# Slot stage: four batches written out, the next batch's scores ahead of the current batch's mix, cross queries from kept turned rows

## Chip, cores and metric

One Trainium2 chip, one core. The metric is the device time of one execution in microseconds (us). TensorE multiplies matrices, VectorE and ScalarE work on rows, POOL (GpSimd) does elementwise work on the side, SP issues loads. In rows of the profile they are PE (PEld: its weight loads), DVE, ACT, POOL and SP.

## The reference, cut to what matters

The kernel computes a small language tower in five stages on 4 sequences of 512 rows with 256 columns: a token stage, a scan stage, a slot stage, a convolution stage and an expert stage. The change is in the slot stage. For every batch `b`, with `xn` the normalised rows of `h`:

```
att  = softmax((slot Wq)(xn Wk)^T / 4) (xn Wv)      # 16 heads x 16 slots = 256 rows of scores
o    = slot + att Wo;   ob = norm(o) * g + b        # 16 slots, one expert each
o2   = o + (silu(ob W1 + b1) * (ob Wg + bg)) W2 + b2
h    = h + softmax((xn cWq)(o2 cWk)^T / 4) (o2 cWv) cWo + c_bo
```

Every slot has an expert of its own, so all of W1, Wg and W2 (16 experts of 1 MB each) are read once.

## The kernel before

`program` runs the stages one after another, with a barrier of all engines between them. In a stage every engine has its own list of instructions; they wait for each other on semaphores, and what stands first in an engine's list goes first. `at` and `need` are such waits.

`slot_stage` (L1056) has three parts.

**Self attention**, a loop over the four batches on each engine (TensorE L1163, ScalarE L1290, VectorE L1370). Ahead of it a setup makes from the slots and the key weights one matrix `md`, so that the scores need no keys: all fourteen small loads are waited for (L1147). One batch on TensorE is: the score in two halves (L1168), the second after the exponent of the first (L1166); the turn of the probabilities (L1174); the mix of the rows with the probabilities (L1180); the value product (L1186); the turn of the next batch's normalised rows (`nm.pe_turn`, L466). VectorE takes the maxima (L1374 to L1380), the statistics of the next batch (`dve_stats`, L436), divides (L1387), normalises the next batch (`dve_apply`, L458) when the mix is done, and sums each head's own block (L1393, L1396). ScalarE takes the exponent (L1295) and copies from the accumulation banks. There is one buffer of normalised rows `xn` and one of turned rows `xT`, both of the helper `Norm` (L417).

Then comes the **join**: output projection (L1193), norm over 64 rows, whose scale and shift are POOL's (L1513, L1515), two turns.

**Expert part**, a loop over four quarters of four experts: the products with W1 and Wg (L1212), the bias sums (L1422), Silu (L1313), the gate product (L1425), a turn (L1217), the down product with W2 (L1223), its turn, the residual (L1431). The weights of one quarter fill the buffers. SP's order for the next quarter is: wait for all four bias sums, load the bias rows (L1135); W1, which waits until two products are done; Wg, which waits for four (both L1139); W2 after the down product (L1142).

**Cross attention** (TensorE L1281): `score` turns the rows of `h` again (`h` is normalised a second time, as the first `xn` is gone), multiplies the blocks of keys with the query weights (L1243) and bias (L1247) and takes the scores (L1255). `mix` makes the slot outputs (L1264), turns the probabilities (L1269) and takes the output (L1277). VectorE makes the blocks (L1448), adds the bias to the scores (L1454), subtracts the maximum (L1459, L1462), divides (L1466, L1468, L1471), adds the residual (L1479). ScalarE takes the exponent (L1330) and copies. POOL adds the output bias to `h` (L1522). The loop has two batches under way.

## Time and profile before

| | us |
|---|---|
| median of 3 runs (lowest, highest) | 2062.16 (2057.24, 2065.3) |
| the profiled execution, device time | 2060.61 |
| its span in the profile | 2058.8 |
| busy in the span: TensorE / weight loads | 1626.3 / 1135.9 |
| busy in the span: VectorE / ScalarE / POOL | 1134.3 / 794.2 / 635.0 |

The profile is one execution. Times in its rows count from the start of the span. A busy TensorE is not TensorE at its peak: its clock is granted at two levels, and the mean is printed as a share of full speed (0.50 is 1.2 GHz, 1.00 is 2.4 GHz). A row of the timeline shows start, length, engine, line of the kernel, operation, tiles and how often; in brackets how long the engine stood idle before and what released it.

### The profile page before, as it was taken

The numbers are of one execution on the slowest core, as the hardware profiler recorded it, in microseconds if no ns is written. First come the engines' busy times: TensorE is split into PE (matmuls) and PEld (weight loads), VectorE is DVE, ScalarE is ACT, GpSimd is POOL, SyncE is SP. The second block draws the span as 40 slices with busy tenths as digits, with TensorE's granted clock in tenths as the row PEclk, the third lists the DMA queues.
The fourth block names the chain that finished last, engine by engine and source line by source line (L and its number), as shares of the span: only waits on it lengthen the run. The fifth ranks groups of instructions, "written<-read, shape, count | busy, mean of one in ns | idle before, by whom it ended". The sixth has DMA issues, their size and how long they took to land. (4 is left out here: it accounts for less than half of the span.)

```text
span 2058.8 us, 23823 instructions
## 1 busy us (share of the span) xinstructions
PE 1626.3 (79%) x7594; PEld 1135.9 (55%) x7594; DVE 1134.3 (55%) x2041; ACT 794.2 (39%) x1352; POOL 635.0 (31%) x574
## 2 busy tenths in 40 slices
PE   6999999985676867877656566586888837999997
PEld 4767676762555656666534322365656524666664
DVE  5787878864889888889923311464334431111111
ACT  4333334313797886887701110132222101222221
POOL 4222222220556656567710100120002132322322
PEclk9999999997798998989957876798999968999999
DMA  3000010000000000000043079108500065111111
GB/s 116 1 14 29 3 38 3 15 0 33 1 1 1 1 1 1 1 1 1 1 166 131 0 272 394 76 0 242 171 1 21 21 240 207 31 31 32 31 31 21
DMA packets 54793, 122.75 MB, mean 60 GB/s; under 512 B 8896, under 2 KB 41536, under 8 KB 46688
## 3 DMA queue, kind: packets, MB, share of 16 engines
q1 hardware_dynamic: 44896, 104.86, 14.4%
q0 software_dynamic: 9792, 16.60, 3.9%
q8 instruction: 52, 0.85, 0.2%
q14 instruction: 53, 0.43, 0.1%
HBM read 91.91 MB, written 29.53 MB: 59 GB/s over the span
## 5 line engine op out<-in xcount | busy, mean ns | idle before, releaser
L883 DVE TENSOR_TENSOR_SCAN s_hs<-s_dA,bank 128x512 f32<-128x512 f32 x256 | 300.1, 1203 | 3.6 <-PE bank L600 1.5
L611 PE MATMUL bank<-ident,s_hs 128*128 128x128 f32 x1024 | 169.4, 292 | 59.6 <-DVE s_hs L883 50.8
L600 PE MATMUL bank<-ident,s_w 128*128 128x128 f32 x1024 | 169.9, 292 | 47.6 <-DVE s_hs L883 32.9
L2071 PE MATMUL bank<-s_w,s_xT 128*128 x468 | 202.1, 568 | 1.7 <-DVE s_hh L2184 1.3
L1000 POOL TENSOR_TENSOR s_w<-s_dtxT,s_bc 128x512 f32<-128x512 f32 x128 | 132.9, 1040 | 160.0 <-PE bank L600 155.4
L742 ACT ACTIVATE s_dA<-s_dt,s_neg_a 128x512 f32<-128x512 f32 x256 | 174.2, 713 | 14.5 <-DVE s_hs L883 14.3
L611 PEld LDWEIGHTS bank<-ident,s_hs 128*128 128x128 f32 x1024 | 125.3, 149 | 83.7 <-DVE s_hs L883 65.5
L600 PEld LDWEIGHTS bank<-ident,s_w 128*128 128x128 f32 x1024 | 127.3, 150 | 79.2 <-DVE s_hs L883 42.2
L39 PE MATMUL bank<-xT,w_in_high 128*128 128x512 f32 x512 | 164.8, 398 | 2.0 <-DVE xT L294 2.0
L1009 POOL TENSOR_TENSOR s_y<-s_y,s_part 128x512 f32<-128x512 f32 x120 | 154.1, 1284 | 12.6 <-ACT s_part L754 12.6
L359 DVE SCALAR_TENSOR_TENSOR acc<-bank,taps,acc 128x511 f32<-128x511 f32 (+2 forms) x192 | 143.1, 746 | 24.5 <-ACT acc L248 20.0
L2183 DVE TENSOR_TENSOR s_hh<-s_s,bank 128x320 f32<-128x320 f32 x39 | 19.1, 489 | 231.2 <-ACT s_s L2119 207.9
L398 POOL TENSOR_TENSOR yg<-yt,sg 128x512 f32<-128x512 f32 x64 | 87.4, 1387 | 157.8 <-DVE yt L281 138.7
L174 PE MATMUL bank<-w_out,yg 128*128 128x256 f32 x512 | 121.8, 399 | 14.5 <-POOL yg L398 14.3
L2071 PEld LDWEIGHTS bank<-s_w,s_xT 128*128 128x128 f32 x468 | 83.2, 191 | 82.4 <-issue 72.1
L174 PEld LDWEIGHTS bank<-w_out,yg 128*128 128x128 f32 x512 | 101.0, 200 | 42.6 <-issue 21.5
L2124 ACT ACTIVATE s_hT<-bank 128x512 f32<-128x512 f32 x39 | 23.3, 597 | 257.0 <-PE bank L2078 257.0
L2087 PE MATMUL bank<-s_w,s_hT 128*128 x468 | 115.2, 388 | 1.1 <-ACT s_hT L2126 1.1
L2218 POOL DMA_INDIRECT out_h<-s_yt,s_xt x39 | 61.8, 1584 | 165.7 <-DVE s_yt L2189 165.7
L39 PEld LDWEIGHTS bank<-xT,w_in_high 128*128 128x128 f32 x512 | 97.0, 189 | 23.9 <-DVE xT L294 2.4
L912 DVE SCALAR_TENSOR_TENSOR s_y<-bank,s_bc,s_y 128x512 f32<-128x512 f32 x120 | 87.9, 732 | 34.5 <-PE bank L611 34.5
L39 PE MATMUL bank<-xT,w_in_low 128*128 128x512 f32 x256 | 100.4, 392 | 0.0
(347 smaller groups left out, 2926.7 us busy)
## 6 DMA issues: line engine op xcount, KB each, us to landing
s_W<-in_s_W SPq DMA_DIRECT2D x32, 1024.0 KB, 15.2
expert_rows<-s_pad SPq DMA_DIRECT2D x8, 2193.0 KB, 20.5
s_Wg<-in_s_Wg SPq DMA_DIRECT2D x16, 1024.0 KB, 18.5
s_w<-in_s_w SPq DMA_DIRECT2D x8, 1408.0 KB, 13.9
s_w<-in_s_w SPq DMA_DIRECT2D x8, 640.0 KB, 15.1
w_in<-in_W_inT SPq DMA_DIRECT2D x4, 1024.0 KB, 6.9
w_out<-in_W_outT SPq DMA_DIRECT2D x4, 512.0 KB, 3.4
s_w_in<-in_s_in SPq DMA_DIRECT2D x2, 1024.0 KB, 5.1
```

The lines of the kernel that those rows point to most:

```text
L39: mm = pe.matmul(out, a, b, start=(start and i == 0), stop=(stop and i == len(terms) - 1))
L174: mm = pe.matmul(bank[PT[j]][:, t * D:(t + 1) * D], yg[:, s % 2, k, (2 * j + t) * P:(2 * j + t + 1) * P], w_out[:, k, :], start=(k == 0), ...
L359: dve.scalar_tensor_tensor(acc[:, m % 2, j:T], pb[:, 0:T - j], taps[:, 4 * m + 3 - j:4 * m + 4 - j], acc[:, m % 2, j:T], ALU.mult, ALU.add ...
L600: mm = pe.transpose(bank[DB[c]][:, t * P:(t + 1) * P], w[:, g % 2, t, c * P:(c + 1) * P], ident[:, :])
L611: mm = pe.transpose(bank[HB[t % 2]][:, c * P:(c + 1) * P], hs[:, g % 2, c, t * P:(t + 1) * P], ident[:, :])
L742: act.activation(dA[:, (g * MI + c) % AHEAD, :], dt[:, b % 2, c, :], ACT.Exp, scale=neg_a[:, c, g % S:g % S + 1]).then_inc(dA_ready, 1)
L883: dve.tensor_tensor_scan(hs[:, g % 2, c, :], dA[:, (g * MI + c) % AHEAD, :], bank[DB[c]][:, :], 0.0, ALU.mult, ALU.add).then_inc(hs_ready, 1)
L912: dve.scalar_tensor_tensor(y[:, b % 2, t, :], state, factor, y[:, b % 2, t, :], ALU.mult, ALU.add).then_inc(y_added, 1)
L1000: pool.tensor_tensor(w[:, g % 2, t, :], dtxT[:, b % 2, t, :], bc[:, b % 2, t, g % S:g % S + 1].broadcast_to([P, INNER]), ALU.mult).then_in ...
L1009: pool.tensor_tensor(y[:, b % 2, t, :], y[:, b % 2, t, :], part[:, t // 2, :], ALU.add).then_inc(part_added, 1)
L2071: mm = pe.matmul(bank[bk][:, 0:c1 - c0], xT[:, i % 3, k, :], w13[:, bass.ds(expert[i], 1), k, c0:c1].rearrange("p o c -> p (o c)"), start= ...
L2087: mm = pe.matmul(bank[6][:, 0:D], hT[0:w, c, :], w2[0:w, bass.ds(expert[i], 1), c, :].rearrange("p o c -> p (o c)"), start=(c == 0), stop= ...
```

## The change

All loops of the stage become straight code. `xn` gets three buffers, `xT` one for each batch. The first five loads get a semaphore of their own. On TensorE the score of batch b+1, both halves in a row, stands between the turn of the probabilities and the mix of batch b, and the turn of batch b+2 between mix and value. In the last batch four query products stand in these places: they multiply the kept turned rows with the query weights, and ScalarE writes the result over `xT` with the bias. So cross attention has no norm, turn, query-weight or bias product; its scores multiply the queries with the key blocks. The tiles of cross attention have two buffers each, in the weight buffers that the experts have left, and the maximum reads the scores from the banks. SP's order in the expert part becomes W1, Wg, bias, W2. Scale and shift of the join go from POOL to VectorE, and POOL's output bias goes into the self part. The weights cWq come unturned. The diff is cut; left out are renamings, `at` written as `need` or `wait_ge`, and bodies that keep their work.

```diff
-        nm = Norm(ctx, nc, K, "s3n", (bank[0], bank[1]))
...
+        st, mv, ve, rstd, spare = sb("st", [P, B, TT, 6]), sb("mv", [P, B, TT, 2]), sb("ve", [P, B, TT]), sb("rstd", [P, B, TT]), sb("spare", [P, 1])
+        xn, xT = sb("xn", [P, 3, TT, D]), sb("xT", [P, B, KD, T])
+        qT = xT
...
+        pre, ug = xn[:, 0:2, :, :].rearrange("p c t d -> p (c t d)"), xn[:, 2:3, :, :].rearrange("p c t d -> p (c t d)")
+        ugT = prT[:, :, :].rearrange("p t (i s) -> p (t i) s", i=2)
...
+        cd, ce = [by_tile(W1[:, i, 0:1, :]) for i in range(2)], [by_tile(W1[:, i, 1:2, :]) for i in range(2)]
+        cp = [by_tile(Wg[:, i, 0:1, :]) for i in range(2)]
+        cpT = [Wg[:, i, 1:2, :].rearrange("p o (g t) -> p (o g) t", g=2) for i in range(2)]
+        blocks_in = lambda x: x.rearrange("p o (k s) -> p (o k) s", s=HS)
+        kblk, vblk = [blocks_in(W1[:, 2 + i, 0:1, 0:KD * HS]) for i in range(2)], [blocks_in(W1[:, 2 + i, 1:2, 0:KD * HS]) for i in range(2)]
+        vw = [Wg[:, 2 + i, 0:1, 0:2 * D].rearrange("p o (g d) -> p (o g) d", d=D) for i in range(2)]
...
-            start(sp, *nm.sems, s_psum, mx_ready, top_ready, nb_ready, pr_exp, rs_ready, pr_ready, prT_psum, prT_ready, g_psum, g_ready,
...
+            for to, src in ((slotT[:, :, :], a["s3_slotT"]), (wts["dWq"][:, :, :], a["s3_dWq"]), (cols[:, :, :], a["s3_cols"]),
+                            (mask[:, :, :], a["s3_mask"]), (wts["dWkT"][:, :, :], a["s3_dWkT"])):
+                sp.dma_start(to, src).then_inc(first_loaded, 16)
+            for n in ("dWv", "dWo", "cWq", "cWk", "cWv", "cWo"):
+                sp.dma_start(wts[n][:, :, :], a["s3_" + n]).then_inc(loaded, 16)
+            for to, src in ((e_b2[:, :, :], a["s3_b2"]), (rows[:, :, :], a["s3_rows"]), (c_bo[:, :], a["s3_cbo"].broadcast_to([P, D]))):
                 sp.dma_start(to, src).then_inc(loaded, 16)
-            sp.dma_start(mask[:, :, :], a["s3_mask"]).then_inc(loaded, 16)
+
+            def load_bias(q):
+                for g in range(G):
+                    sp.dma_start(e_bias[GW * g:GW * g + B, :], a["s3_bias"][q * G + g:q * G + g + 1, :].broadcast_to([B, 2 * F])).then_inc(bias_loaded, 16)
+
             sp.wait_ge(bias_zero, 1)
-            with sp.Fori(0, NQ) as q:
-
-                at(sp, pre_ready, q * 4)
-                for g in range(G):
-                    sp.dma_start(e_bias[GW * g:GW * g + B, :], a["s3_bias"][bass.ds(q * G + g, 1), :].broadcast_to([B, 2 * F])).then_inc(bias_loaded, 16)
-                for w, name, done, used in ((W1, "s3_W1", W1_loaded, q * 4), (Wg, "s3_Wg", Wg_loaded, q * 4)):
-                    at(sp, u_psum, used - (2 if w is W1 else 0))
+            load_bias(0)
+            for q in range(NQ):
+                for w, name, done, used in ((W1, "s3_W1", W1_loaded, 4 * q - 2), (Wg, "s3_Wg", Wg_loaded, 4 * q)):
+                    need(sp, u_psum, used)
                     for g in range(G):
                         sp.dma_start(w[:, g, :, :], a[name][q * G + g]).then_inc(done, 16)
-                at(sp, y_psum, q)
+                if q:
+                    sp.wait_ge(pre_ready, 4 * q)
+                    load_bias(q)
+                need(sp, y_psum, q)
...
+            def score(b):
+                pe.wait_ge(xT_ready, b + 1)
+                need(pe, pr_exp, 2 * b)
+                for g in range(2):
+                    for k in range(KD):
+                        mm = pe.matmul(bank[2 + g][:, :], md[:, k, g * P:(g + 1) * P], xT[:, b, k, :], start=(k == 0), stop=(k == KD - 1))
+                    mm.then_inc(s_psum, 1)
...
+            def query(b):
+
+                if b % 2 == 0:
+                    pe.wait_ge(xT_ready, B)
+                else:
+                    pe.wait_ge(pr_exp, 2 * B)
+                need(pe, q_ready, KD * (b - 1))
+                for m in range(KD):
+                    for k in range(KD):
+                        mm = pe.matmul(bank[2 * (b % 2) + m][:, :], wts["cWq"][:, k, m * P:(m + 1) * P], xT[:, b, k, :], start=(k == 0), stop=(k == KD - 1))
+                mm.then_inc(q_psum, 1)
...
+            turn(1)
+            pe.wait_ge(setup_dve, 4)
+            score(0)
+            pe.wait_ge(loaded, 16 * 9)
+            for b in range(B):
+                if b == B - 1:
+                    query(0)
+                turn_probs(b)
+                if b + 1 < B:
+                    score(b + 1)
+                else:
+                    query(1)
+                mix_inputs(b)
+                if b + 2 < B:
+                    turn(b + 2)
+                elif b == B - 1:
+                    query(2)
+                value(b)
+            query(3)
...
-                nm.pe_turn(pe, b + AGAIN)
...
+            def cross_score(b):
+                pe.wait_ge(kblk_ready, KD * (b + 1))
+                need(pe, cd_ready, 2 * (b - 1))
                 for q in range(2):
                     for t in range(2):
                         for k in range(KD):
-                            mm = pe.matmul(bank[5 + q][:, t * HS:(t + 1) * HS], nm.xT[:, k, (2 * q + t) * P:(2 * q + t + 1) * P], mb[:, k, :], start=(k == 0), stop=(k == KD - 1))
+                            mm = pe.matmul(bank[2 * (b % 2) + q][:, t * HS:(t + 1) * HS], qT[:, b, k, (2 * q + t) * P:(2 * q + t + 1) * P], kblk[b % 2][:, k, :],
+                                           start=(k == 0), stop=(k == KD - 1))
...
+            def slot_outputs(b):
+                pe.wait_ge(vblk_ready, KD * (b + 1))
+                need(pe, cpT_ready, 2 * b)
                 for g in range(2):
                     for k in range(KD):
-                        mm = pe.matmul(bank[4][:, g * D:(g + 1) * D], vblk[:, k, g * P:(g + 1) * P], wts["cWo"][:, k, :], start=(k == 0), stop=(k == KD - 1))
+                        mm = pe.matmul(bank[4][:, g * D:(g + 1) * D], vblk[b % 2][:, k, g * P:(g + 1) * P], wts["cWo"][:, k, :], start=(k == 0), stop=(k == KD - 1))
...
+            def turn_cross(b):
+                pe.wait_ge(cp_ready, b + 1)
+                pe.wait_ge(vw_ready, b + 1)
...
+            def cross_output(b):
+                pe.wait_ge(cpT_ready, 2 * b + 2)
+                need(pe, h_ready, 2 * b)
...
+            cross_score(0)
+            slot_outputs(0)
+            for b in range(B):
+                if b + 1 < B:
+                    cross_score(b + 1)
+                turn_cross(b)
+                cross_output(b)
+                if b + 1 < B:
+                    slot_outputs(b + 1)
...
+            copy_turned(0)
+            copy_turned(1)
+            exponent(0)
+            for b in range(B):
+                if b == B - 1:
+                    copy_query(0)
+                copy_probs(b)
+                if b + 1 < B:
+                    exponent(b + 1)
+                else:
+                    copy_query(1)
+                copy_mixed(b)
+                if b + 2 < B:
+                    copy_turned(b + 2)
+            copy_query(2)
+            copy_query(3)
...
+            copy_slot_outputs(0)
+            for b in range(B):
+                cross_exponent(b)
+                copy_cross(b)
+                if b + 1 < B:
+                    copy_slot_outputs(b + 1)
...
+            statistics(0)
             dve.memset(e_bias[:, :], 0.0).then_inc(bias_zero, 1)
+            normalise(0)
             dve.memset(hx[:, :, :, :], 0.0).then_inc(bias_zero, 1)
-            nm.dve_stats(dve, 0)
...
+            statistics(1)
...
+            normalise(1)
+            dve.wait_ge(setup_dve, 4)
+            below_max(0)
+            for b in range(B):
+                if b + 2 < B:
+                    statistics(b + 2)
+                divide(b)
+                if b + 2 < B:
+                    normalise(b + 2)
+                if b + 1 < B:
+                    below_max(b + 1)
+                if b:
+                    own_heads(b - 1)
+            own_heads(B - 1)
...
+            dve.tensor_tensor(og[:, :], on[:, :], rows[:, 2, :], ALU.mult).then_inc(join, 1)
+            dve.wait_ge(join, KD + 6)
+            dve.tensor_tensor(ob[:, :], og[:, :], rows[:, 3, :], ALU.add).then_inc(join, 1)
...
+            for b in range(B):
+                cross_below_max(b)
+                if b + 1 < B:
+                    need(dve, vw_psum, b)
+                    blocks(b + 1, vc, vblk, vblk_ready)
+                if b + 2 < B:
+                    blocks(b + 2, kc, kblk, kblk_ready)
+                cross_divide(b)
+                if b:
+                    residual(b - 1)
             residual(B - 1)
...
+            for b in range(B):
+                deviation(b)
+            pool.wait_ge(loaded, 16 * 9)
+            for b in range(B):
+                pool.wait_ge(xn_ready, b + 1)
+                hb = h[:, b, :, :]
+                pool.tensor_tensor(hb, hb, c_bo[:, :].rearrange("p (o d) -> p o d", o=1).broadcast_to([P, TT, D]), ALU.add).then_inc(hb_ready, 1)
```

## Rows read from the trace of the kernel before

**Rows 1.** Stretches of the slot stage: us, busy PE, PEld, DVE, ACT, POOL, clock, DMA
```profile
1050.00:1177.50 127.50, 72.78 (x224) 48.51 (x224) 41.20 (x135) 18.81 (x38) 7.11 (x10) 0.75 0.32 120
...
1309.60:1395.50 85.90, 60.95 (x288) 50.46 (x288) 54.50 (x117) 22.75 (x35) 17.70 (x12) 0.92 0.00 0
```

**Rows 2.** Timeline, setup and first batch: start, us, engine, line, operation, idle before
```profile
1066.26 1.89 PE L1151 MATMUL bank<-s_slotT,s_dWq 128*128 128x16 f32 x8 [5.58 <-DMA s_mask<-in_s_mask]
...
1075.92 3.78 PE L1168 MATMUL bank<-s3n_xT,s_md 128*128 128x512 f32 x4 [1.12 <-DVE s_md L1368]
...
1090.14 1.97 PE L1174 MATMUL bank<-ident,s_pr 128*128 128x128 f32 x8 [4.33 <-DVE s_pr L1387]
...
1092.80 6.78 PE L1180 MATMUL bank<-s_prT,s3n_xn 128*128 128x256 f32 x16 [0.69 <-ACT s_prT L1299]
```

**Rows 3.** Stretches of self attention (columns as rows 1)
```profile
1093.00:1096.00 3.00, 3.00 (x8) 2.37 (x9) 0.00 (x0) 0.00 (x0) 0.00 (x0) 0.50 1.03 429
...
1099.60:1104.30 4.70, 2.87 (x16) 2.38 (x16) 3.20 (x8) 1.68 (x3) 0.00 (x0) 1.00 0.00 0
...
1153.00:1177.00 24.00, 14.53 (x48) 9.70 (x48) 8.39 (x28) 4.58 (x10) 1.47 (x2) 0.86 0.00 0
```

**Rows 4.** Timeline of the fourth batch of self attention and the projection after it
```profile
1153.29 1.98 PE L1168 MATMUL bank<-s3n_xT,s_md 128*128 128x512 f32 x4 [1.25 <-ACT s3n_xT L472]
...
1172.37 1.38 DVE L458 TENSOR_SCALAR s3n_xn<-h,s3n_mv,s3n_rstd 128x256 f32 x4 [8.48 <-PE bank L1180]
...
1173.02 1.99 PE L1186 MATMUL bank<-s_gT,s_dWv 128*128 128x256 f32 x8 [0.69 <-ACT s_gT L1302]
...
1174.85 1.04 PE L466 MATMUL bank<-ident,s3n_xn 128*128 128x128 f32 x8
...
1177.52 1.08 PE L1193 MATMUL bank<-s_dWo,s_attb 128*64 128x256 f32 x4 [1.63 <-DVE s_attb L1399]
```

**Rows 5.** Timeline of the join and the expert part, with SP's load issues
```profile
1181.18 0.77 POOL L1513 TENSOR_TENSOR s_og<-s_on,s_rows 64x256 f32<-64x256 f32 x1 [0.52 <-DVE s_on L1410]
...
1184.38 5.30 PE L1212 MATMUL bank<-s_W,s_hx 128*32 128x512 f32 x32 [1.11 <-DVE s_hx L1417]
...
1195.95 2.05 SPq L1139 DMA_DIRECT2D s_W<-in_s_W  x4
...
1211.00 5.64 PE L1212 MATMUL bank<-s_W,s_hx 128*32 128x512 f32 x32 [4.24 <-DMA s_W<-in_s_W]
...
1288.36 6.21 PE L1212 MATMUL bank<-s_Wg,s_hx 128*32 128x512 f32 x32 [3.90 <-DMA s_Wg<-in_s_Wg]
```

**Rows 6.** DMA queues from 1183 to 1320 us: rate by slice, code packets
```profile
GB/s 5 0 0 29 177 421 414 419 419 419 421 421 421 220 184 419 421 421 421 421 421 421 421 155 294 421 421 419 414 421 421 419 402 26 0 0 0 0 0 0
...
q8 instruction: 2, 0.03, 0.1%
```

**Rows 7.** Timeline of cross attention
```profile
1311.65 0.47 DVE L1439 TENSOR_SCALAR s_vc<-bank,s_cols 128x64 f32<-128x64 f32 x2 [0.42 <-PE bank L1233]
...
1316.69 0.75 DVE L1448 TENSOR_TENSOR s_gT<-s_mask,s_kc 128x256 f32<-128x256 f32 x2
...
1329.91 3.15 POOL L1522 TENSOR_TENSOR h<-h,s_c_bo 128x1024 f32 x1
...
1330.78 3.40 DVE L458 TENSOR_SCALAR s3n_xn<-h,s3n_mv,s3n_rstd 128x256 f32 x4
...
1330.96 1.28 ACT L1330 ACT_TABLE_LOAD   x1 [8.06 <-DVE s_ugT L1462]
...
1332.26 1.06 ACT L1330 ACTIVATE s_ug<-s_ugT 128x1024 f32<-128x1024 f32 x1
...
1347.00 3.72 PE L1277 MATMUL bank<-s_vw,s_pre 128*128 128x256 f32 x16 [0.96 <-ACT s_pre L1339]
...
1386.08 1.21 DVE L1466 TENSOR_REDUCE s_cs<-s_ug 128x64 f32<-128x1024 f32 x1
...
1389.19 1.09 PE L1269 MATMUL bank<-ident,s_prT 128*128 128x128 f32 x8 [0.98 <-DVE s_prT L1471]
```

More of the change, by code:

```diff
@@ L1098, in slot_stage @@
+        stats, var, veps, rstd_ready, xn_ready, xT_psum, xT_ready = (sem(n) for n in ("stats", "var", "veps", "rstd_ready", "xn_ready", "xT_psum", "xT_ready"))
         s_psum, mx_ready, top_ready, nb_ready, pr_exp, rs_ready, pr_ready = (
@@ L1149, in _ @@
+            turn(0)
+            pe.wait_ge(first_loaded, 16 * 5)
             for m in range(KD):
@@ L1350, in _, with statistics, normalise @@
         def _(dve):
+            def statistics(b):
+                for t in range(TT):
+                    i = dve.bn_stats(st[:, b, t, :], h[:, b, t, :])
+                i.then_inc(stats, 1)
+                dve.wait_ge(stats, b + 1)
+                dve.memset(spare[:, :], 0.0)
+                for t in range(TT):
+                    i = dve.bn_aggr(mv[:, b, t, :], st[:, b, t, :])
+                i.then_inc(var, 1)
+            def normalise(b):
+                dve.wait_ge(rstd_ready, b + 1)
+                need(dve, g_psum, b - 2)
+                for t in range(TT):
+                    i = dve.tensor_scalar(xn[:, b % 3, t, :], h[:, b, t, :], mv[:, b, t, 0:1], rstd[:, b, t:t + 1], ALU.subtract, ALU.mult)
+                i.then_inc(xn_ready, 1)
```

443 lines of the change are left out of this document (183 added, 260 removed).

## Prediction

> **What bounds the kernel now.** I first read the stretches of the slot stage, the only stage that the change touches. It has three parts: slot self attention (1050 to 1177.5 us), the expert products (from 1184.4), cross attention (1309.6 to 1395.5). TensorE, the busiest engine, works 73 of 127.5 us in the first and 61 of 86 in the last [rows 1]. No engine is full, so each part is a chain with waits in it. Second I read the timeline of each part, to see which wait ends last.
>
> In self attention one batch is one chain: score, softmax, turn, mix, value, next batch. TensorE's turn of the probabilities waits 4.33 us for VectorE [rows 2]. Between such waits the granted clock falls: 0.50 while the mix of the first batch runs, 1.00 only after it [rows 3]. From the first score (1075.92) to the output projection (1177.52) four batches take 101.6 us, 25.4 each [rows 2, 4].
>
> In the expert part the weights bind: TensorE is released by landing loads from 1211.00 to 1288.36 [rows 5], and the DMA rate stands at 421 GB/s with a dip between quarters [rows 6]. Cross attention is bound by a chain over VectorE and ScalarE; it ends 6.3 us after its last turn at 1389.19 [rows 1, 7].
>
> All times below are on the clock of this profiled execution, which took 2060.6 us (span 2058.8). The median of the runs shown is 2062.2, so 1.6 above.
>
> **Setup.** TensorE's first product waits 5.58 us for the last of fourteen loads [rows 2]. Now it waits for five that are issued first. The statistics also go ahead of the bias memset, which I put at 1.4 for the first turn. So the product can start at 1059.3 instead of 1066.26; bounds 1058 and 1066 (the five land no earlier). I take 1059.3: nine of fourteen loads no longer stand before it. From there to the score took 9.66; the change puts a normalise (1.38 [rows 4]) and a turn (1.97, as the other eight transposes at the low clock [rows 2]) between. First score: 1072.3.
>
> **Self attention.** Both halves of a score now run back to back; 3.78 each at the low clock [rows 2] make 7.2 without the shared tail: 1079.5. The softmax behind it, statistics included, is unchanged: 4.33, then the turn 1.97: 1085.8. Now the second batch's score goes ahead of the first's mix. It runs at the low clock, since in the first batch TensorE had 0.50 from 1090.14 to past 1096 and 1.00 only at 1099.6 [rows 2, 3]: 1093.0. From there TensorE's queue holds work, and I price it at the full clock: score 3.7 (twice 1.98 less a tail), turns 1.04, value 1.99 [rows 4], mix 3.7 (16 records of 256 columns, as the output product of rows 7; 6.78 at the low clock). One batch is 11.5. VectorE is busy 8.4 per batch [rows 3], and its new order puts the last heads' sum and the next statistics ahead of the division that TensorE waits for. Less the normalise (1.38) and the first half's maximum, done during the score, some 6.5 stand between a score's end and that division, against 6.7 of mix, turn and value. TensorE binds, narrowly. Batch 0 ends at 1099.8, batch 1 at 1111.3, batch 2 (nothing to turn, so value waits 0.75 for its copy) at 1122.5. Batch 3 carries four query products, each like a score: 1.04 + 3.7 + 2.0 + 4 x 3.7 = 21.5, to 1144.0; the last query stands in TensorE's queue ahead of the output projection. That starts at 1144.1 instead of 1177.52: **-33.4**.
>
> POOL's four bias additions, 3.15 each, leave cross attention and run in self attention from about 1098 on. Beside one, VectorE's normalise took 3.40 [rows 7] instead of 1.38 [rows 4]. One normalise and the small maximum steps of batch 2 can meet them. Bounds 0 and 6; TensorE comes to the turn that waits for them at 1111.3 only, so I take 1.5. **-31.9** in all.
>
> **Join.** Two multiplications on POOL, 0.77 the first [rows 5], become VectorE work in the chain that ends at 1184.38, where an operation of that size takes about 0.4: **-0.8**; at worst nothing.
>
> **Expert part.** The next quarter's W1 no longer stands behind the bias loads in SP's queue, which wait for all four sums. It goes out when two W1 products are done, 5.30 after 1184.38, so at 1189.7 instead of 1195.95: -6.25 [rows 5]. Behind it SP holds Wg, then the bias, then W2; the wait that the later loads stand behind is W2's, for the previous down product. Worked forward, every load is issued some 10 us before the queue would run dry. From 1211.00 to 1288.36 seven loads of 4 MB took 11.05 each; at 421 GB/s [rows 6] they take 9.96, 7.6 less, of which I leave 1.5 to the bias loads. The bias reaches VectorE about when Wg reaches TensorE, so it delays nothing. TensorE's and VectorE's own chain is next: 24 per quarter (1184.38 to 1211.00 less the most of the 4.24 waited) to 27 at the lower clock, against 30 for the loads. From the last Wg on nothing changes. **-12.4**; bounds -6 (the rate stays) and -16.
>
> **Cross attention.** Norm, turn, copy, the query-weight product and the bias product go: the queries are there. Keys and values end at 1312.1 [rows 7]. Then a block product 0.75, the score 6.8 (as the mix of rows 2, at the low clock), slot outputs 2.0 (as value): 1321.7. Then ScalarE, in order: copy 0.7, table load 1.28, exponent 1.06; then VectorE's sum, reciprocal and product, 3.11 (1386.08 to 1389.19) [rows 7]. First turn: 1328.0. TensorE's own work per batch would be 11.3. But the change adds a wait: ScalarE's copy of the slot outputs of batch b+1 stands ahead of exponent b+1, and TensorE makes those outputs only after the output product of batch b. From turn to turn: 2.0 to the output product (1.04 and a wait of 0.96), 3.7, slot outputs 2.0, copy 0.75, exponent 1.15, division 3.1: 12.7. Three of these and the 6.3 at the end: 1372.4 instead of 1395.5: **-23.1**; bounds -27 (TensorE alone) and -15 (the low clock for half of it).
>
> In this trace the exponent starts 0.02 after its table load ends [rows 7], so a switch costs 1.28; the change keeps one of three. The Trainium skill (ScalarE: Activation LUTs, What ACT_TABLE_LOAD costs) adds a drain of about 1.38 us to each switch. By it the end would come 1.4 later, at 1994. The rows show no such gap, and the sum goes by them.
>
> **Sum:** 31.9 + 0.8 + 12.4 + 23.1 = 68.2; 2060.6 - 68.2 = 1992.4, or 1994 against the median. I forecast 1993.
>
> **Rivals.**
> *POOL's additions hold VectorE.* If each small step of the maximum waits for the addition under way, batch 2 comes 6 late instead of 1.5, TensorE falls idle, and a score and a mix at the low clock lose about 3.5 more: 2001. For: the 3.40. Against: the slack above. Chance 0.12. The Trainium skill (GPSIMD Engine Reference, Specifications) has this engine's memory interface contend with VectorE's two-port modes, which fits the 3.40; whether steps of one element are held, no row here shows.
>
> *The loads keep their pace.* If the queue was full anyway, the expert part gains nothing: 2005. For: slices at 421 most of the time. Against: slices at 220, 184 and 155 between quarters, while loads wait for the bias [rows 6]. Chance 0.10.
>
> *The clock doesn't rise.* Then a batch costs TensorE 21.5 and a query 7: self attention ends 10 later than now, cross attention takes 5 longer, and with join and expert part the sum is 2062, no change: the stage would be rewritten and not shortened. For: 0.75 in the first part. Against: 0.92 in the last [rows 1], where TensorE has as many waits as the new batches. Chance 0.03.
>
> *Slower: code.* The loops become straight code, which has to be fetched through the same DMA engines that the weights keep full. While the looped expert part ran, 2 code packets were fetched [rows 6]. Say that ten are needed now; if TensorE stood still for each behind a 4 MB load, 10 us, that is 100, and the kernel would end at 2093. It decides from eight packets on. For: no part of this stage is straight code under full queues. Against: the 2 packets cost no wait that lacks a named releaser. Chance 0.03.
>
> **Numbers.** My forecast has 0.72; its own range is 1984 to 2004: the better bounds of cross attention, expert part and additions (-4, -4, -1), and as much and a little more for clock and handoffs the other way. With the POOL and pace cases, alone or with some of those, the range is 1980 to 2012; outside are the clock and code cases and about 0.12 of the rest. Half a per cent, 10 us, is about what a measurement of this kernel can tell from no change. Faster 0.94 (forecast, POOL, pace), same 0.03 (clock), slower 0.03 (code).
>
> **What would show it.** In the changed profile: the first product at about 1059; batches of 11 to 12 us with the clock at 1.00 from the second batch's mix; expert loads at 421 GB/s without dips, that part some 12 shorter; turns 12.7 apart in cross attention with the exponent behind a copy; one table load there. If TensorE waits for the division of batch 2, the POOL case holds; if the slice rates still dip, the pace case; if TensorE idles without a releaser, code. Self attention over 105 us (1050 to the projection) or cross attention over 75 would make the prediction wrong.

## Result and profile after

The changed kernel takes **1991.85 us** (median of 4 runs, 1991.59 to 1997.06); the kernel before, on the same chip, 2061.36. The ratio is 0.9669 [0.9644, 0.9694]. The profiled execution has a span of 1989.8 us, 69.0 less than before. The forecast was 1993, range 1980 to 2012.

To compare parts, both executions are aligned on the end of the scan stage's last residual (1050.41 before, 1052.51 after). "Self" runs from there to the output projection, "expert" from the first product with W1 to the last copy of the down product, "cross" from there to the end of the last residual. All are us.

| | before | after | measured | forecast |
|---|---|---|---|---|
| self, with setup | 127.1 | 83.7 | -43.4 | -31.9 |
| join (projection to first W1 product) | 6.9 | 5.8 | -1.1 | -0.8 |
| expert | 123.8 | 116.4 | -7.4 | -12.4 |
| cross | 87.3 | 65.7 | -21.6 | -23.1 |

These are -73.5; the stages around it, in which no code changed, were 4.5 longer in this execution, which leaves the 69.0. First the three stretches of the profile after (columns as [rows 1]):

```profile
1052.50:1142.00 89.50, 69.86 (x260) 47.19 (x261) 45.92 (x129) 23.22 (x49) 15.12 (x14) 0.86 0.48 171
1142.00:1258.40 116.40, 70.25 (x550) 26.22 (x550) 17.74 (x33) 12.87 (x13) 0.00 (x0) 0.77 0.86 328
1258.40:1324.10 65.70, 49.96 (x210) 40.62 (x210) 33.75 (x59) 12.09 (x17) 0.00 (x0) 0.87 0.00 0
```

In the first, TensorE was busy for 72.78 of 127.5 us before [rows 1], now for 69.86 of 89.5, with the join counted in: it is the waits that went. The busy time stayed almost the same because four query products of 3.6 us came in, while more of the work ran at the full clock (mean 0.86, before 0.75). The timeline of self attention after, which answers to [rows 2, 4]:

```profile
1060.69 1.72 PE L1208 MATMUL bank<-s_slotT,s_dWq 128*128 128x16 f32 x8
...
1072.93 4.99 PE L1164 MATMUL bank<-s_xT,s_md 128*128 128x512 f32 x8
...
1082.19 1.62 PE L1173 MATMUL bank<-ident,s_pr 128*128 128x128 f32 x8 [4.27 <-DVE s_pr L1452]
1083.60 4.77 PE L1164 MATMUL bank<-s_xT,s_md 128*128 128x512 f32 x8
1088.21 3.62 PE L1181 MATMUL bank<-s_prT,s_xn 128*128 128x256 f32 x16
...
1094.35 1.04 PE L1173 MATMUL bank<-ident,s_pr 128*128 128x128 f32 x8
...
1104.04 1.99 PE L1189 MATMUL bank<-s_gT,s_dWv 128*128 128x256 f32 x8 [0.89 <-ACT s_gT L1355]
1105.87 1.04 PE L1173 MATMUL bank<-ident,s_pr 128*128 128x128 f32 x8
...
1136.20 1.08 PE L1240 MATMUL bank<-s_dWo,s_attb 128*64 128x256 f32 x4
...
1092.80 7.50 DVE L1432 TENSOR_SCALAR s_xn<-h,s_mv,s_rstd 128x256 f32<-128x256 f32 x4 [0.31 <-POOL s_rstd L1600]
...
1100.93 0.21 DVE L1442 TENSOR_SCALAR s_top<-s_mx,s_sbias 128x1 f32<-128x1 f32 x1
...
1092.74 7.09 POOL L1608 TENSOR_TENSOR h<-h,s_c_bo 128x1024 f32<-128x1024 f32 x3
1100.38 2.35 POOL L1608 TENSOR_TENSOR h<-h,s_c_bo 128x1024 f32<-128x1024 f32 x1 [0.55 <-DVE s_xn L1432]
```

Only the first turn of probabilities (L1173) still waits, 4.27 us; the second and third have no bracket. From turn to turn it is 11.5 (1094.35 to 1105.87), as forecast. The last four lines, of VectorE and POOL, show the additions hold the normalise (7.50 us), and the one-element step at 1100.93 not.

The expert part, timeline and DMA rate in 3.5 us slices from 1140 (answers to [rows 5, 6]):

```profile
1141.97 6.31 PE L1260 MATMUL bank<-s_W,s_hx 128*32 128x512 f32 x32 [0.76 <-issue]
...
1148.34 1.98 SPq L1141 DMA_DIRECT2D s_W<-in_s_W  x4
...
1165.34 1.77 SPq L1147 DMA_DIRECT2D s_W<-in_s_W  x4
...
1175.26 5.03 PE L1260 MATMUL bank<-s_Wg,s_hx 128*32 128x512 f32 x32 [4.92 <-DMA s_Wg<-in_s_Wg]
...
1205.51 5.26 PE L1260 MATMUL bank<-s_Wg,s_hx 128*32 128x512 f32 x32 [5.01 <-DMA s_Wg<-in_s_Wg]
...
1229.31 5.32 PE L1260 MATMUL bank<-s_W,s_hx 128*32 128x512 f32 x32 [3.76 <-issue]
...
1239.59 5.29 PE L1260 MATMUL bank<-s_Wg,s_hx 128*32 128x512 f32 x32 [4.97 <-DMA s_Wg<-in_s_Wg]
...
GB/s 0 2 51 417 431 424 414 431 316 140 428 419 414 426 421 419 417 426 290 264 410 426 426 417 417 428 426 417 250 393 279 80 0 0 0 5 0 0 0 0
```

The load goes out 6.4 us after the first product with W1 (11.6 before, [rows 5]). But the rate still dips three times (to 140, 264 and 250; the 279 and 80 behind them are the end of the queue), and TensorE waits 5 us for Wg in each of the last three quarters. Two waits ahead of products with W1 have no named releaser ("issue"), 0.76 us and 3.76 us.

Cross attention after (answers to [rows 7]):

```profile
1276.27 1.22 PE L1307 MATMUL bank<-ident,s_Wg 128*128 128x128 f32 x8 [2.70 <-DVE s_Wg L1570]
1278.18 6.55 PE L1318 MATMUL bank<-s_Wg 128*128 128x256 f32 x16 [0.69 <-ACT s_Wg L1407]
...
1291.19 1.09 PE L1307 MATMUL bank<-ident,s_Wg 128*128 128x128 f32 x8 [1.28 <-DVE s_Wg L1570]
1293.02 3.72 PE L1318 MATMUL bank<-s_Wg 128*128 128x256 f32 x16 [0.74 <-ACT s_Wg L1407]
...
1303.20 1.09 PE L1307 MATMUL bank<-ident,s_Wg 128*128 128x128 f32 x8 [1.28 <-DVE s_Wg L1570]
...
1315.21 1.97 PE L1307 MATMUL bank<-ident,s_Wg 128*128 128x128 f32 x8 [4.73 <-DVE s_Wg L1570]
...
1270.77 1.28 ACT L1396 ACT_TABLE_LOAD   x1
1272.06 1.06 ACT L1396 ACTIVATE s_W<-s_W 128x1024 f32<-128x1024 f32 x1
...
1286.49 0.60 ACT L1401 ACTIVATE s_Wg<-bank 128x512 f32<-128x512 f32 x1 [8.36 <-PE bank L1299]
1286.98 1.05 ACT L1396 ACTIVATE s_W<-s_W 128x1024 f32<-128x1024 f32 x1
```

The exponent (1286.98) starts as the copy ahead of it ends; the copy had waited 8.36 us for its product. That is the order on ScalarE of which the prediction spoke. One table load is left.

### The profile page after: what moved, and what is told of

The parts are those of the page before. It is cut to its first block and busy times, and to the rows that moved or that the text cites. A ratio compares the mean times of both kernels' runs of the same rounds, so it can differ in the third digit from the quotient of the medians.

```text
span 1989.8 us, 23062 instructions
## 1 busy us (share of the span) xinstructions
PE 1606.3 (81%) x7538; PEld 1127.0 (57%) x7538; DVE 1115.7 (56%) x1967; ACT 783.5 (39%) x1337; POOL 623.8 (31%) x562
## 5 line engine op out<-in xcount | busy, mean ns | idle before, releaser
L1009 POOL TENSOR_TENSOR s_y<-s_y,s_part 128x512 f32<-128x512 f32 x120 | 154.1, 1284 | 11.7 <-ACT s_part L754 11.7
L174 PE MATMUL bank<-w_out,yg 128*128 128x256 f32 x512 | 122.3, 400 | 14.9 <-POOL yg L398 14.7
L2155 PEld LDWEIGHTS bank<-s_w,s_xT 128*128 128x128 f32 x468 | 83.7, 192 | 83.3 <-issue 73.0
L174 PEld LDWEIGHTS bank<-w_out,yg 128*128 128x128 f32 x512 | 101.3, 200 | 43.3 <-issue 21.5
L248 ACT ACTIVATE acc<-bank,taps 128x512 f32<-128x512 f32 x64 | 49.9, 780 | 131.0 <-PE bank L39 131.0
```

What stands on the lines that cost most here:

```text
L174: mm = pe.matmul(bank[PT[j]][:, t * D:(t + 1) * D], yg[:, s % 2, k, (2 * j + t) * P:(2 * j + t + 1) * P], w_out[:, k, :], start=(k == 0), ...
L1009: pool.tensor_tensor(y[:, b % 2, t, :], y[:, b % 2, t, :], part[:, t // 2, :], ALU.add).then_inc(part_added, 1)
L2155: mm = pe.matmul(bank[bk][:, 0:c1 - c0], xT[:, i % 3, k, :], w13[:, bass.ds(expert[i], 1), k, c0:c1].rearrange("p o c -> p (o c)"), start= ...
```

## Experiments

All runs change the kernel after, so differences are against its 1991.85 (span 1989.8). "To Wg" runs from the first product with W1 to the last quarter's product with Wg; it leaves out the tail, whose length varies with the clock. The stretches are those of one execution each.

| run | median us | ratio to before | self | to Wg | expert | cross |
|---|---|---|---|---|---|---|
| the kernel after | 1991.85 | 0.9669 [0.9644, 0.9694] | 83.7 | 97.6 | 116.4 | 65.7 |
| 1 first biases only | 1984.99 | 0.9633 [0.9606, 0.9660] | 82.1 | 89.4 | 108.1 | 67.1 |
| 2 bias ahead of W1 | 2000.61 | 0.9699 [0.9669, 0.9730] | 82.0 | 103.4 | 122.2 | 68.5 |
| 3 exponent first | 1980.14 | 0.9604 [0.9580, 0.9628] | 84.1 | 96.7 | 116.2 | 54.3 |
| 4 score late | 2008.11 | 0.9741 [0.9717, 0.9766] | 99.3 | 97.4 | 115.9 | 65.7 |
| 5 POOL late | 1989.16 | 0.9636 [0.9620, 0.9652] | 81.1 | 95.4 | 113.8 | 65.7 |
| 6 biases early | 1987.13 | 0.9628 [0.9610, 0.9646] | 82.2 | 89.8 | 108.2 | 67.0 |
| 7 score 0 before turn 1 | 1988.02 | 0.9627 [0.9611, 0.9643] | 78.5 | 97.4 | 116.2 | 65.9 |
| 8 = 3 + 5 + 6 | 1969.50 | 0.9534 [0.9518, 0.9550] | 81.1 | 88.5 | 106.4 | 54.3 |
| 9 sixteen rows | 2000.21 | 0.9694 [0.9671, 0.9717] | 83.7 | 104.8 | 122.6 | 68.5 |
| 10 = 3 + 5 + 7 + 9 | 1982.12 | 0.9608 [0.9585, 0.9630] | 77.4 | 106.8 | 126.9 | 54.4 |
| 11 = 3 + 5 + 6 + 7 | 1967.51 | 0.9541 [0.9522, 0.9561] | 77.4 | 88.8 | 106.7 | 54.3 |
| 12 bias by copy | 1991.52 | 0.9656 [0.9636, 0.9677] | 83.7 | 95.9 | 115.6 | 68.6 |

The kernel before took 2061.2 to 2064.1 us beside these runs (2064.1 beside runs 5 to 8), and the intervals of the ratios are 3 to 6 us wide to each side. So medians of two rows that differ by a few us prove nothing by themselves, and the argument goes by the stretches.

**1, 2: what the dips are.**

```diff
-                if q:
-                    sp.wait_ge(pre_ready, 4 * q)
-                    load_bias(q)
                 need(sp, y_psum, q)
```

Run 1 drops these lines (and VectorE's wait for the later loads); run 2 moves them ahead of the loop over W1 and Wg.

> The changed kernel without the bias loads of the second, third and fourth quarter and without the wait ahead of them; these experts use the first quarter's bias rows, so the biases of experts 4 to 15 are left out (128 KB a quarter, of 12 MB). Theory: the dips of the DMA rate between the quarters (140 to 250 GB/s for 3.5 to 4 us, three times) are the bias loads themselves, 4 rows of 8 KB at a time. Then the dips vanish, the rate stays at 410 to 430, Wg's products wait 1 to 4 us less in each quarter, and the expert part (first up product to the last quarter's output copy) goes from 116.4 to 106 to 109 us: 1981 to 1984 us in all. Rival: the dips are a gap in SP's queue or in what buffers are free, whatever is loaded there. Then only the 0.4 MB themselves go, 1 us, the dips stay, and the time is 1990 to 1992.

> The changed kernel with the queue order of before: from the second quarter on, the wait for the last additions and the four bias loads stand ahead of W1 and Wg again. It tells what the moved loads are worth by themselves. Theory: W1's first load goes out 5 to 6 us later (after all four up products and additions of the first quarter, not after two products), the dips stay but move to the start of W1, and the expert part grows by 5 to 7 us, from 116.4 to about 122: 1997 to 1999 us. Rival: the queue order also made the DMA gaps longer or shorter in every quarter: then the loss is 12 us (2004) as the forecast had it, or under 2 us.

The DMA rate of run 1, slices as above:

```profile
GB/s 0 0 56 407 426 435 410 421 428 419 417 421 433 407 421 421 428 414 421 419 424 419 421 428 417 419 421 424 227 0 0 0 0 5 0 0 0 0 0 0
```

Its last product with Wg, and the rate of the kernel after around the first dip, in 0.5 us slices from 1160 (busy share of the DMA engines in tenths, and GB/s):

```profile
1231.82 5.76 PE L1257 MATMUL bank<-s_Wg,s_hx 128*32 128x512 f32 x32 [6.26 <-DMA s_Wg<-in_s_Wg]
...
DMA  9999998989989999999999899968479999899899
GB/s 377 459 442 410 426 459 360 442 360 442 459 360 475 410 393 475 377 442 426 393 377 98 98 147 115 164 66 115 82 295 442 442 377 475 360 442 459 360 475 393
```

No dip is left, and the expert part is 8.3 shorter. Run 1 drops SP's wait for the sums together with the loads, but the wait isn't the dip: in the kernel after, the W2 load that stands behind it was issued at 1165.34, and the rate fell only at 1170.5. So the dips are the bias loads: to Wg, three times 128 KB cost 8.2 us, 2.7 each on average, where at 421 GB/s each would take 0.3. The cost is uneven: counted from the first product with W1, Wg's products come 3.7, 3.9 and 8.2 us sooner in the second, third and fourth quarter. That each would wait 1 to 4 us less didn't come: the waits are 1.59, 4.76 and 6.26, since with the queue at its full rate the weights still bind. The median is 1 above the theory's range; cross attention took 1.4 more. Run 2 loses 5.8 in the expert part, as the theory had it: the queue order is worth the earlier first load and no more. Its median lies 1.6 above the theory's range; in the profiled execution cross attention took 2.8 more, by a rhythm told in the last section, and the self part 1.7 less.

**6: the same biases, loaded early.** They go in pieces of 4 rows by 2 KB into tiles that the self attention has left, while no weights move.

```diff
+                if q == 1:
+                    sp.wait_ge(s_psum, 2 * B)
+                    load_parts((1, 0), (1, 1), (1, 2), (1, 3), (3, 0), (3, 1))
+                    sp.wait_ge(prT_psum, 2 * B)
...
-                    dve.tensor_tensor(pre[:, c * 512:(c + 1) * 512], bank[c][:, :], e_bias[:, c * 512:(c + 1) * 512], ALU.add).then_inc(pre_ready, 1)
+                    dve.tensor_tensor(pre[:, c * 512:(c + 1) * 512], bank[c][:, :], bias[q][c], ALU.add).then_inc(pre_ready, 1)
```

> The changed kernel with all biases computed with, but those of the last three quarters loaded early, in pieces of 4 rows by 2 KB, into tiles that the self attention has done with (and one new tile of 4 KB a partition), in the stretch of 1111 to 1141 us in which no DMA ran; 48 small loads in place of 12. Theory from the run without these loads: in that stretch they cost nothing, the dips in the expert part vanish, and it goes from 116.4 to 108 to 109 us: 1983.5 to 1985.5 us. Rival: each small load takes as long as a large one (a dip of 3.5 to 4 us for 4 of them), so that 48 of them need 42 to 48 us of DMA, run past the first W1 load at 1148 and push the weights back: 1990 to 2005 us.

The first and the last of these loads, and the rate (as above):

```profile
1109.11 1.28 SPq L1144 DMA_DIRECT2D s_dWq<-in_s_bias  x4
...
1136.05 1.27 SPq L1144 DMA_DIRECT2D s_dWo<-in_s_bias  x4
1146.91 2.00 SPq L1163 DMA_DIRECT2D s_W<-in_s_W  x4
...
GB/s 0 2 215 433 417 431 421 414 421 431 419 414 417 431 417 417 426 428 407 419 426 428 414 421 428 421 417 405 66 0 0 0 5 0 0 0 0 0 0 0
```

All are issued 10 us before W1, and the expert part goes to 108.2: the theory holds for the part. The median, 1987.1, lies 1.6 above the range given, and its runs spread from 1983.0 to 1989.9; cross attention took 1.3 more in the profiled one.

**9, 12: what of a bias load costs.**

```diff
                 for g in range(G):
-                    sp.dma_start(e_bias[GW * g:GW * g + B, :], a["s3_bias"][q * G + g:q * G + g + 1, :].broadcast_to([B, 2 * F])).then_inc(bias_loaded, 16)
+                    sp.dma_start(e_bias[GW * g:GW * g + 16, :], a["s3_bias"][q * G + g:q * G + g + 1, :].broadcast_to([16, 2 * F])).then_inc(bias_loaded, 16)
```

that is run 9; in run 12 these lines become

```diff
+                for b in range(B):
+                    sp.dma_start(e_bias[b::GW, :], a["s3_bias"][q * G:(q + 1) * G, :]).then_inc(bias_loaded, 16)
```

> The changed kernel with each bias load writing 16 equal rows of 8 KB in place of 4 (rows 4 to 15 of a group are never read from). Four times the bytes, 512 KB a quarter in place of 128, in the same 4 loads at the same place. It asks what of the bias loads costs. Theory: that a load of 4 rows keeps only a few of the 16 DMA engines and the others wait for it; a load of 16 rows goes to all. Then the dips shrink to what 512 KB cost at 420 GB/s, 1.2 us a quarter, and the expert part goes from 116.4 to 110 to 113 us: 1985 to 1989 us. Rival: a row costs its time whatever else: four times the rows, dips of 10 us and more, and the expert part grows by 15 to 25 us: 2007 to 2017 us.

> The changed kernel with the same 16 bias rows a quarter at the same place, in the same number of loads, but each load takes four different rows of DRAM to one copy in each of the four groups, where before a load took one row of DRAM four times. It asks whether the dips come from reading one row several times at once. Theory: they do; then they shrink from 3.5 to 4 us to 2 us or less, and the expert part goes from 116.4 to 110 to 113 us: 1984 to 1989 us. Rival: a small load between large ones costs its time whatever it reads (4 loads of 4 rows 2.8 us a quarter, 4 loads of 16 rows 4.8 us by the runs before): dips as they are, expert part 115 to 117, 1989 to 1993 us.

The rates of run 9 and of run 12:

```profile
GB/s 0 2 73 419 426 433 412 424 302 126 370 424 421 424 414 421 421 421 309 180 375 419 417 424 421 426 419 421 265 199 353 410 267 19 0 0 0 5 0 0
```

```profile
GB/s 0 2 136 419 431 428 412 426 307 339 426 421 419 417 424 419 419 412 257 410 419 421 426 419 419 428 419 316 365 257 96 9 0 0 0 5 0 0 0 0
```

Neither theory of run 9 holds: with four times the rows the cost to Wg goes from 2.7 to 5.1 us a quarter (7.2 / 3 = 2.4 more), so it doesn't shrink and isn't fourfold. In run 12 the dips are less deep, but of the 8.2 us to Wg only 1.7 come back, and the expert part and the time stay within the rival's ranges. Reading one row four times is at most a small part of it.

The Trainium skill (DMA: Bandwidth & Descriptors, Rules for kernel authors) says that a load that leads with a broadcast of c copies is kept to c engines at most. The theory of run 9 was that, and its time speaks against it as the whole cause. The Trainium skill (SBUF — State Buffer, Door 1: The DMA port swizzle) puts the partitions 0 to 3 and 32 to 35 on one port, 64 to 67 and 96 to 99 on another, at 27.2 GB/s a port. By it the 16 rows of a quarter go through two ports, 64 KB each, 2.4 us as an estimate; the 2.7 here is near it, and so are the 2.2 of run 12, whose rows go to the same partitions. Run 9 would by it keep its 2.7 (64 KB on each of eight ports) and showed 5.1, so that rule isn't the whole cause either. What slows the weights' packets then stays open; rows spread over other partitions weren't tried.

**3: the order on ScalarE.**

```diff
             copy_slot_outputs(0)
+            cross_exponent(0)
             for b in range(B):
-                cross_exponent(b)
                 copy_cross(b)
                 if b + 1 < B:
+                    cross_exponent(b + 1)
                     copy_slot_outputs(b + 1)
```

> The changed kernel with one step of ScalarE's order changed in the cross part: the exponent of the next batch stands ahead of the copy of its slot outputs. Theory: the order on ScalarE sets the 12.0 us between turns (the exponent of batch b+1 waits for a copy that waits for a product behind batch b's output). With the exponent first the next turn waits for VectorE alone or for TensorE's own work: turns 10 to 11 us apart, idle TensorE before the turns under 2.5 us instead of 3.5 to 4.7, the clock not falling before the last turn, the end of the stage 5 to 9 us earlier: 1983 to 1987 us. Rival: VectorE (below-max, blocks, divide, residual) sets the turn to turn time: then 0 to 2 us are gained, 1990 to 1992.

```profile
1288.46 1.04 PE L1307 MATMUL bank<-ident,s_Wg 128*128 128x128 f32 x8
...
1298.98 1.04 PE L1307 MATMUL bank<-ident,s_Wg 128*128 128x128 f32 x8
...
1306.98 1.06 PE L1307 MATMUL bank<-ident,s_Wg 128*128 128x128 f32 x8 [0.78 <-ACT s_Wg L1401]
...
1312.54 0.69 DVE L1578 TENSOR_TENSOR h<-bank,h 128x512 f32<-128x512 f32 x1 [0.96 <-PE bank L1318]
```

The second and third turn (L1307) have no wait ahead of them and stand 10.5 apart, the last one 8.0 behind; TensorE's own work is the bound. (Between the first two it is 13.4, with the first output product still at the low clock.) Cross attention went from 65.7 to 54.3 and the time by 11.7, more than the 5 to 9 expected. Of the 11.4 us, 1.6 and 1.5 came in the first two rounds, 4.0 in the last, which has no score in it, and 2.6 behind the last turn (output product 3.72 instead of 5.49). The other 1.7 came ahead of the first turn, where the order is unchanged: it stands 16.2 behind the last copy of the expert part instead of 17.9, as it does in runs 1, 2, 6, 9 and 12 too. So the order itself is worth 9.7 here. (The expectation's idle time of 3.5 to 4.7 ahead of the turns was misread: in the kernel after it is 1.28 to 4.73.)

**4: the scores not beside the batch before.** The diff is TensorE's part, cut; on ScalarE and VectorE the order changes to match.

```diff
                 turn_probs(b)
-                if b + 1 < B:
-                    score(b + 1)
...
                 value(b)
+                if b + 1 < B:
+                    score(b + 1)
```

> The changed kernel with the next batch's scores not beside the current batch: score b+1 behind value b on TensorE, its exponent behind the copy of the mixed inputs and the next turned rows on ScalarE, its maximum behind own_heads b on VectorE. Buffers, written-out code, setup order and the cross queries stay. Theory: the scores beside the current batch are what shortened the self attention. Then TensorE stands still for 4.3 us or more in each of three batches while ScalarE and VectorE make the probabilities, and the clock falls again: the part from the last residual of the scan to the output projection (83.7 us) becomes 97 (idle time alone) to 112 (with the lower clock): 2005 to 2020 us. Rival: setup and buffers, not the order, made the gain: under 5 us, 1992 to 1997.

```profile
1090.04 3.60 PE L1164 MATMUL bank<-s_xT,s_md 128*128 128x512 f32 x8
1097.81 1.97 PE L1173 MATMUL bank<-ident,s_pr 128*128 128x128 f32 x8 [4.17 <-DVE s_pr L1452]
1100.47 6.61 PE L1181 MATMUL bank<-s_prT,s_xn 128*128 128x256 f32 x16 [0.69 <-ACT s_prT L1350]
```

The self part grows by 15.6 and the time by 16.3, inside the theory's range. (Its first turn is 28.2 after the scan, as in run 6; against that run's 82.2 it grows by 17.) The price has two parts, both in these lines: the wait of 4.17 before the turn, and the mix at the low clock behind it (6.61, against 3.62 in the kernel after).

**5: POOL's additions.** They stand behind the join and wait for the first quarter's `hx`.

> The changed kernel with POOL's four additions to h moved from beside the self attention to behind its deviation for the join, waiting for the first quarter's hx. Theory: beside the self attention they hold VectorE's normalise of the fourth batch (7.50 us instead of 1.38), but TensorE feels only 0.9 us of it, since the scores of the next batch are already made. Then normalise is back at 1.4 us, the part from the scan's last residual to the output projection goes from 83.7 to 82.5 to 83.7, and the time stays within 1.5 us of 1991.85. Rival, from the forecast: the lock costs up to 6 us: 1986 to 1988.

```profile
1091.43 1.38 DVE L1432 TENSOR_SCALAR s_xn<-h,s_mv,s_rstd 128x256 f32<-128x256 f32 x4 [0.31 <-POOL s_rstd L1600]
...
1101.62 1.97 PE L1189 MATMUL bank<-s_gT,s_dWv 128*128 128x256 f32 x8
```

The normalise is back at 1.38, and the second value product no longer waits (0.89 in the kernel after). The self part is 2.6 shorter, but 1.5 of that came before any addition ran: the first turn is 28.2 after the scan, against 29.7. Run 6, which keeps the additions and has the same 28.2, takes 82.2; run 8, which is run 6 with the additions moved and a swap in the cross part, takes 81.1; so the lock (VectorE held by POOL's additions) costs 1.1. The time went down by 2.7, out of the theory's 1.5 and short of the rival's 4. The expert part was 2.6 shorter in this execution: 1.3 of it stands in its first product with W1, which took 5.02 us at a higher clock instead of 6.31, so that the next load of W1 went out that much earlier; for the rest no cause is shown.

**7: why the first score was faster than priced.**

```diff
-            turn(1)
             pe.wait_ge(setup_dve, 4)
             score(0)
+            turn(1)
```

and ScalarE's `exponent(0)` ahead of `copy_turned(1)`.

> The changed kernel with the first batch's scores ahead of the turning of the second batch on TensorE, and the first exponent ahead of the copies of that turning on ScalarE. It asks why score 0 took 5.0 us and not the 7.2 that the forecast took from the kernel before. Theory: turning batch 1 right ahead of score 0 made TensorE's work unbroken from 1071.2, and the clock rose at 1075.7, in the middle of score 0. With score 0 first it begins 1 to 1.5 us earlier, at 1069.9 on the same scale, but at the low clock for all or nearly all of it (6.5 to 7.2 us) and the rise comes later, so that batch 0 and 1 gain nothing or lose 1 to 3 us: 1991 to 1995 us. Rival: the order doesn't matter to the clock: score 0 takes 4.5 to 5.0 us, and the stage ends 1 to 1.5 us earlier: 1990.5.

Stretches of run 7 (columns as [rows 1]) and its first score:

```profile
1068.00:1070.00 2.00, 2.00 (x6) 1.55 (x6) 0.36 (x5) 0.00 (x0) 1.21 (x2) 0.50 0.93 174
1070.00:1072.00 2.00, 1.15 (x11) 1.04 (x9) 0.88 (x3) 0.00 (x0) 0.00 (x0) 1.00 0.95 315
...
1071.93 3.70 PE L1164 MATMUL bank<-s_xT,s_md 128*128 128x512 f32 x8 [0.85 <-DVE s_md L1477]
```

The theory fell: with the turn behind it the score ran wholly at the full clock (3.70). The clock rose in the setup's own products, at 1070 (14.6 after the scan), and not through the turn. Nor did the new order make it rise: in run 6, whose setup is that of the kernel after, it rose 14.6 after the scan too, but fell again at 18.0, in the wait for the second batch's normalise, and score 0 began at 0.50 (4.59 us). In the kernel after and runs 3, 9 and 12 the same instructions saw it rise only 23 to 24 after the scan. The self part of run 7 is 78.5, 3.8 less than the 82.2 of run 6; the rival had said 1 to 1.5, so it fell too.

**8, 10, 11: together.**

> The changed kernel with three edits together: biases of the last three quarters loaded early (all of them computed with), the next batch's cross exponent ahead of the copy of its slot outputs, and POOL's additions behind the join. Theory: they lie in different parts and add up: 1991.9 less 7.5 (early biases) less 11.7 (exponent first, as measured) less 0 to 1 is 1972 to 1973.5 us. Rival: the parts touch (POOL's additions beside the expert part hold VectorE there, the clock at the start of the cross part differs): 1975 to 1981 us.

> The changed kernel with four edits: bias loads of 16 rows (in place of early loads in pieces), exponent first in the cross part, POOL's additions behind the join, and score 0 ahead of turning batch 1. Theory: 1969.5 (three edits with early biases) less 3.7 for score 0 first, and the bias loads of 16 rows give 3.6 us of their 8 back: 1968 to 1971. Rival (a row costs its time): 1985 or more.

> The changed kernel with four edits: biases loaded early in pieces, exponent first in the cross part, POOL's additions behind the join, and score 0 ahead of turning batch 1 on TensorE and ScalarE. Theory: the last adds its 3.7 us to the 1969.5 of the other three: 1964.5 to 1967 us, and the self part (81.1 us with the three) becomes 77 to 78. Rival: the earlier score 0 only moves the idle time to the next wait when POOL is out of the way: 1968 to 1970.

Run 8 lies 2.5 below what was expected: against the kernel after its self part is 2.6 shorter, its expert part 10.0 and its cross part 11.4, so the edits don't get in each other's way. Run 10 shows that loads of 16 rows are the wrong way: its expert part is 126.9, and its 1982.1 us lie between theory and rival. Run 11 has the lowest median, 1967.5 us, 24.3 below the kernel after. Its self part is 77.4, as expected; its time lies half a us above the theory's range. Whether it is better than run 8 isn't shown: its median is 2.0 lower, but its ratio to the kernel before is 0.9541 and run 8's 0.9534, and the intervals overlap.

## Why the prediction came out, and where it did not

The total is 1 us off, but by terms that err both ways: self attention 11.5 better than forecast, expert part 5.0 and cross attention 1.5 worse, and the stages around 4.5 longer. That they cancel is luck.

**Setup** held: the first product came 7.7 earlier on the aligned clock (forecast 7.0), the first score 5.1 (3.6).

**Self attention**: the mechanism held, and run 4 shows one part of it: the scores beside the batch before are worth 15.6 of the 43.4. The other 27.8 stay in run 4. There the first score is 6.1 earlier than in the kernel before, and from it to the projection the four batches take 79.9 us with the query products, where before they took 101.6 without. The sum had priced the rest of this, both halves of a score in a row and the buffers; no run separates them. The mis-sized term is the clock of the first batch. The forecast took both scores at 7.2, "since in the first batch TensorE had 0.50" before [rows 3]; they took 4.99 and 4.77. That is 4.6 of the 11.5; 1.5 came with the earlier first score, 1.6 from batch 3 (19.9 from its first query, not 21.5), 1.5 is the allowance for the lock, whose wait lies inside these stretches, and the rest shorter tails between products. The slices in which the clock rose, before and after (columns as [rows 1]):

```profile
1084.00:1086.00 2.00, 1.81 (x3) 0.34 (x1) 0.15 (x1) 0.00 (x0) 0.00 (x0) 0.66 1.04 430
...
1074.00:1076.00 2.00, 2.00 (x3) 0.77 (x3) 0.00 (x0) 0.26 (x1) 0.00 (x0) 0.57 0.99 410
```

The price was read from a stretch whose waits the change itself removes: before, TensorE stood still for 5.58 us ahead of the setup products [rows 2] and its clock stood at 0.50 (1.2 GHz) until past 1084, 35 us after the scan; without that gap it was at 1.00 (2.4 GHz) by 1076, 23 after the scan, in run 7 by 1070. That the gap is the reason isn't shown. Run 7 shows that the turn of batch 1 is not; since the same setup saw the clock rise at two times in different executions, part of it may be chance, and the cause stays open.

**POOL's additions**: forecast 1.5, measured 1.1. The lock was larger than [rows 7] told (7.50, not 3.40: three of the four short operations took 2.43 to 2.46 us, as long as the additions beside them, 2.37 to 2.41; the fourth, between two additions, took 0.40), but the slack the prediction named absorbed it. The one-element steps were not held (L1442 0.21 beside an addition), which decides against the POOL rival. The Trainium skill (GPSIMD Engine Reference, Specifications) names such contention for two-port modes; the normalise fits that, 7.50 beside the additions and 1.38 without; whether it runs in such a mode, no row shows.

**Expert part**: the step that failed is "expert loads at 421 GB/s without dips". The forecast read the dips at 220, 184 and 155 [rows 6] as a queue that waits for the bias, and left 1.5 for the loads themselves. Runs 1 and 6 show the loads as the whole of it, 8.2 and 7.8 to the last Wg. The first term was right: -6.25 forecast for the earlier issue, 5.2 seen at the issue, 5.8 given back in run 2. The bound of -6 (the rate stays) was nearly the truth. The rival "the loads keep their pace", at 0.10, was right that the rate stays, but its outcome, an expert part that gains nothing, didn't come.

**Cross attention**: the order on ScalarE bound it, as forecast, and run 3 took it away. First turn 17.9 after the last copy of the expert part (forecast 19.8). Turns 14.9, 12.0 and 12.0 apart, 38.9 in all (38.1); the first round is long by its output product at the low clock, 6.55 instead of 3.72. The end was 8.9 instead of 6.3: before the last turn TensorE stood still for 4.73, and the last turn and product ran at the low clock.

Of the other rivals, the clock rose, and code came to 4 packets of q8 and one of q14 in the expert part (fewer than the eight from which that rival decides). Its sign, an idle TensorE without a releaser, shows twice, in 0.76 us up to 1141.97 and in 3.76 us up to 1229.31. No code packet falls into either (around the second the nearest start at 1210.5 and 1243.7), and the product behind the second also needs a load of W1, as the one behind the 4.24 of [rows 5] did; so code isn't shown to have cost anything. The table load of 1.28 is followed by the exponent 0.01 later, as the sum assumed.

## What to carry to other kernels

When a queue's rate dips where it also waits, ask first what is being transferred in the dip: taking that load out costs one run, and a look at when the next loads were issued tells a wait from a transfer. Put small loads where no large ones run. An in-order engine that does two jobs per round should do first the one that the next round waits for; here a swap of two calls on ScalarE was worth some 10 us, more than the rewrite's own expert term. And a price read at the low clock is a bound for new work and not its price: here the same instructions ran at either level in different executions.

## What the runs showed of the hardware

Bias loads of 128 KB in a full queue cost 2.7 us on average, nine times their bytes' share. In the first dip the rate was 66 to 164 GB/s for 4 us (1170.5 to 1174.5), with the DMA engines shown 80% busy or more for the first 2.5 of them.

The same cross part, order unchanged, ran in two rhythms. In the kernel after and runs 4, 5 and 7 the later turns are 12.0 apart, with output products of 3.72; in runs 1, 2, 6, 9 and 12 they are 13.7 apart, with 5.41, the low clock falling on that product each time. In the first group the first turn stands 17.9 behind the last copy of the expert part, in the second 16.2, so the longer rounds begin earlier. A line of run 1:

```profile
1283.47 5.41 PE L1315 MATMUL bank<-s_Wg 128*128 128x256 f32 x16 [0.74 <-ACT s_Wg L1404]
```

So a wait that repeats in each round cost once more through the clock in five of nine executions. Why an execution falls into one rhythm or the other isn't shown beyond that. In run 3, without such waits, the later turns are 10.5 apart, though its first turn stands at 16.2 too.
